# Mamba-2 mixer with a ternary MLP: the product inside a chunk split by columns, softplus operands in PSUM, one addition moved from VectorE to GpSimd

## The chip, the cores and the metric

The kernel runs on one core of one Trainium2 chip. The metric is the device time of one execution, in microseconds. Each core has TensorE (matrix products into PSUM), VectorE, ScalarE and GpSimd (elementwise work; GpSimd reads and writes SBUF only), and SyncE, which issues the DMA transfers here. The engines run by themselves and meet at semaphores.

## The reference

Input x is 1024 tokens by 512. The output is x + layernorm(mixer(layernorm(x))), followed by the same form around a ternary MLP of width 1376. What matters here is the mixer, a Mamba-2 layer with 128 heads of 64 columns, 8 groups, a state of 128 and chunks of 128 tokens:

```python
A_cumsum = jnp.cumsum(Ac, axis=-1)
Lmat = jnp.exp(segment_sum(Ac))
Gm = jnp.einsum('bclhn,bcshn->bclsh', Cch, Bch)
M = Gm * jnp.transpose(Lmat, (0, 2, 3, 4, 1))
Y_diag = jnp.einsum('bclsh,bcshp->bclhp', M, xch)
states = jnp.einsum('bclhn,bclhp->bchpn', B_decay, xch)
Y_off = jnp.einsum('bclhn,bchpn->bclhp', Cch, states) * state_decay[..., None]
y = (Y_diag + Y_off).reshape(Bz, L, H, P) + D_residual
```

Before it: an input projection, a causal convolution of 4 taps with silu on x, B and C, and dt = softplus(dt + dt_bias). After it: an RMS norm over the 8192 columns, a product with silu(gate), and the output projection. All is float32; dt's cumulative sum runs over the 128 tokens of a chunk.

## The kernel before

**Tiling.** The 128 heads are worked in 16 steps of 8 heads (512 columns), two to a group of B and C. Each step goes through the 8 chunks of 128 tokens. One chunk of one step is a *slot*; there are 128, numbered n = 16g + 8·half + c. The loop over g is written for its first and last pass and runs as a hardware loop in between. All engines go through the slots in the same order, each with its own list, written out by hand; nothing is planned by costs.

**Products in three parts.** Projections are made from float32r halves: each operand is split into a high part (ScalarE copies it, L518, L532, L537) and a low part (GpSimd subtracts, `low`, L382), and TensorE multiplies high by high, low by high and high by low (`product`, L957). Products inside the scan (L1072, L1094, L1101) and the transposes are plain float32.

**A slot on TensorE.** In slots c = 0, 1, 3, 4, 6 it begins with a *unit*: 24 products of 512 columns that project one tile of 128 convolution channels for the step that comes next (for the last of them B or C of the next group). It waits for the low half of that unit's weights (`unit_l`) and for the taps of the unit before. Then, or in c = 2, 5, 7 at once: transposes of the slot before's z (they wait for `xtok`, since both use the PSUM bank `p_tr`), the gate product (12 of 512 columns), y between chunks (`p_yoff`, L1072, not in c = 0), the chunk's state (`p_state`, L1094, not in c = 7), the products inside the chunk (`p_ydiag`, L1101, one of 64 columns for each head), the transposes of the next slot's x (L990), B·C where a group begins its 8 chunks (L997, L998), and the output projection of the slot before (12 of 512 columns, L957).

**A slot on VectorE.** The mask's product with B·C (L882, `mmat`), the three taps of the unit (L698), the low part of z (L721), silu of the gate (L901), then L908 (the product between chunks times its decay, into `y`, `yoff_e`), the state's decay (L920), `y + xskip` (L926, `y_sum`), the state's sum (L930), `y + p_ydiag` (L714; in c = 0 `p_ydiag + xskip`, L711), y times gate (L717), the unit's silu (L703) and the sum of the output (L729).

**A slot on GpSimd.** It waits for ScalarE's copy `xtok` and makes `xdec` (L472), `xdt` (L476) and `xskip` (L482, the skip product D·x); it masks the next slot's decay matrix (L422), which the DMA queue has brought; then come the low half of a unit's weights (c = 0, 2, 3, 5, 7; each is for the unit that follows on TensorE), one of four low parts of the next step's gate weights (c = 2 to 5), the output weights' low parts (c = 0) and their scaling (c = 7, L404). `xskip` may be written anew when `skip_added` has seen L926 done.

**A slot on ScalarE.** High halves, square of y, tap 0 of the unit (L522), z's high half (L556), tanh for the gate (L666), tanh of the unit (L528), eight exponentials for the next slot (L544), `xtok` (L549).

**The front part.** Before the first slot the input is normalised and transposed, and units 0 to 6 are projected. Unit 0 is dt: ScalarE makes exp(-|dt|) (L585), VectorE the softplus as a series of 12 steps in two halves (`softplus_step`, L815 to L823, on tiles `a_dt`, `abc`, `gb` in SBUF), then the cumulative sum (`tensor_tensor_scan`, L839). TensorE transposes dt and the sum (L1041, L1044); VectorE copies both out of PSUM (L850, L851) and builds four tables, which go to scratch in DRAM (L327, L331) and back step by step (`load_tabs`, L294 to L298). GpSimd adds the taps of units 1 and 2 meanwhile (L441), VectorE makes those of units 3 to 6 (L698). The first unit of the slots waits for the taps of unit 5.

Of the kernel before, what the change touches and what calls it, by code (L numbers as in the profile page):

```python
# [26 lines left out]
ACT = mybir.ActivationFunctionType  # L27
# [31 lines left out]
POOL_UNITS = 2  # L59
UNIT_SLOTS = [0, 1, 3, 4, 6]  # L60


# [59 lines left out]
def mamba(nc, sem, sb, o):  # L122
# [17 lines left out]
    with inner:  # L140
# [48 lines left out]
        p_acs = psum[:, 4:6, :].rearrange("p b n -> p (b n)").rearrange("p (c h) -> p c h", c=NCH)  # L189

        prod_b = psum[:, 6:8, :].rearrange("p b n -> p (b n)")

# [66 lines left out]

        def skip_added(eng, hs, m, c):  # L260
            if c == 0:
                eng.wait_ge(sem["y"], m + 1)
            else:
                eng.wait_ge(sem["y_sum"], 7 * hs + c)

        def groups(eng, group):
# [17 lines left out]
        def _(sp):  # L284
# [38 lines left out]
            for u in range(PRE, PRE + 2):  # L323
                sp.wait_ge(sem["unit_l"], u - 1)
                load_unit(u, unit_tile(0, 0, u - PRE))
            sp.wait_ge(sem["dtdec"], 1)
            sp.dma_start(tabs_d.rearrange("s p n -> p s n"),  # L327
                         xch[1][:, :, :].rearrange("p a n -> p (a n)").rearrange("p (s n) -> p s n", s=HSTEPS)
                         ).then_inc(sem["tabs_out"], 16)
            sp.wait_ge(sem["e_last"], 1)  # L330
            sp.dma_start(e_last_d.rearrange("s p n -> p s n"),  # L331
                         bc_next[:, 0, :].rearrange("p (s n) -> p s n", s=HSTEPS)).then_inc(sem["tabs_out"], 16)
            load_abc(1, 1, 0)
            sp.wait_ge(sem["tabs_out"], 32)
            load_tabs(0, 0)
            sp.wait_ge(sem["gate_l"], KT)
            sp.dma_start(raw[:, :], w_out[0, :, :]).then_inc(sem["raw_in"], 16)

            def group(g, first, last):
# [34 lines left out]
        def _(pool):  # L374
# [84 lines left out]
            def group(g, first, last):  # L459
                for half in range(2):  # L460
                    for c in range(NCH):
# [16 lines left out]
                        if not start:  # L478
                            skip_added(pool, hs - 1 if c == 0 else hs, n - 1, (c - 1) % NCH)
                        else:  # L480
                            pool.wait_ge(sem["unit_l"], PRE + 1)
# [3 lines left out]
                        if c < NCH - 1 or more:  # L485

                            mask(n + 1, (c + 1) % 2, 8 * g + (8 * half + c + 1) // 2 + 1)
                        s = split_in(c, half, last)
                        if s is not None:
# [22 lines left out]
        def _(act):  # L512
# [66 lines left out]
            for i in range(2):  # L579
                act.wait_ge(sem["unit_ready" if i else "dt_half"], 1)  # L580
                act.activation(half_of(soft, i), half_of(p_prod3, i), ACT.Identity, bias=hcol[:, 0:1]).then_inc(sem["dt_lin"], 1)
                act.wait_ge(sem["dt_lin"], i + 1)
                act.activation(half_of(a_dt, i), half_of(soft, i), ACT.Abs).then_inc(sem["dt_abs"], 1)
                act.wait_ge(sem["dt_abs"], i + 1)
                act.activation(half_of(a_dt, i), half_of(a_dt, i), ACT.Exp, scale=-1.0).then_inc(sem["dt_exp"], 1)  # L585
            unit_high(2, 0, False)
# [107 lines left out]
        def _(dve):  # L694
# [10 lines left out]
            def finish_y(m, c, hs, start):  # L705
                dve.wait_ge(sem["ydiag"], m + 1)
                if c == 0:
                    dve.wait_ge(sem["xskip"], m + 1)
                    if not start:
                        dve.wait_ge(sem["ysq"], m)  # L710
                    dve.tensor_tensor(y[:, :], p_ydiag, xskip[:, :], ALU.add).then_inc(sem["y"], 1)  # L711
                else:
                    dve.wait_ge(sem["y_sum"], 7 * hs + c)
                    dve.tensor_tensor(y[:, :], y[:, :], p_ydiag, ALU.add).then_inc(sem["y"], 1)  # L714
                dve.wait_ge(sem["y"], m + 1)
# [89 lines left out]

            u_half, series = abc[0][:, :, :], abc[1][:, :, :]

            def softplus_step(k, i):
                t, u, r, v = (half_of(ap, i) for ap in (a_dt, u_half, series, soft))
                if k == 0:  # L810
# [33 lines left out]
            def pre_silu(u):  # L844
# [16 lines left out]
            dve.wait_ge(sem["e_tab"], 1)  # L861
            dve.tensor_tensor(acs_t, last_bc, acs_t, ALU.subtract).then_inc(sem["decay_in"], 1)
            pre_silu(4)
            dve.wait_ge(sem["decay"], 1)
            dve.tensor_tensor(tab_stage[:, :, 2, :, :], acs_t.rearrange(by_step, s=HSTEPS),
                              dts.rearrange(by_step, s=HSTEPS), ALU.mult).then_inc(sem["dtdec"], 1)
            pre_taps(5)
# [4 lines left out]
            def group(g, first, last):  # L872
                for half in range(2):
                    for c in range(NCH):
# [35 lines left out]
                        if c < NCH - 1:  # L910
# [6 lines left out]
                            else:  # L917
# [4 lines left out]
                                                  ).then_inc(sem["s_dec"], 1)  # L922
                        if c > 0:
                            dve.wait_ge(sem["xskip"], n + 1)
                            dve.wait_ge(sem["yoff_e"], 7 * hs + c)
                            dve.tensor_tensor(y[:, :], y[:, :], xskip[:, :], ALU.add).then_inc(sem["y_sum"], 1)  # L926
                        if 0 < c < NCH - 1:
# [23 lines left out]
        def _(pe):  # L951
# [97 lines left out]
            def group(g, first, last):  # L1049
                for half in range(2):  # L1050
                    for c in range(NCH):
# [47 lines left out]
                        for h in range(HH):  # L1099
                            hc = slice(h * HEAD_P, (h + 1) * HEAD_P)  # L1100
                            mm = pe.matmul(p_ydiag[:, hc], abc[c % 2][:, h, :], xdt[:, hc], start=True, stop=True)  # L1101
                        mm.then_inc(sem["ydiag"], 1)
# [283 lines left out]
```

## Time and profile before

| | us |
|---|---|
| median of 3 runs | 1991.11 (1990.74 to 1992.73) |
| profiled execution, its own time | 1989.4 |
| its span, first to last instruction | 1987.3 |
| TensorE busy (products) | 1897.3 (95%) |
| TensorE weight loads | 1531.8 (77%) |
| VectorE busy | 1531.7 (77%) |
| GpSimd busy | 1147.8 (58%) |
| ScalarE busy | 988.6 (50%) |

The three stretches of the span are the front part (0 to 107 us), the 128 slots (107 to about 1785 us) and the end with the second norm and the MLP. The mean granted TensorE clock is 0.982 of full speed. PE is TensorE's matmul, PEld its weight load, which may lie beside it; DVE is VectorE, ACT ScalarE, POOL GpSimd. Busy shares are shares of time with at least one instruction under way, so a busy PE is not one at its peak. A float32 product appears as two matmuls and two weight loads.

### The profile page before, as it was taken

Reading aid. Unit: us, or ns where it says so; the run is one execution under the profiler, and the core shown is the slowest. Engines: PE = TensorE matmul, PEld = TensorE weight load, DVE = VectorE, ACT = ScalarE, POOL = GpSimd, SP = SyncE. Lnnn points to the kernel's source line nnn. Section 1 sums busy time; section 2 is a strip of 40 time slices with the busy share of each in tenths; the row PEclk is TensorE's granted clock in tenths of the full one; section 3 lists DMA queues with packets and bytes.
Section 4 is the critical chain, followed back from the end, with each engine's and each line's share of the span. In section 5 each row is a group of like instructions: output and inputs, shape, how many; then the busy total and the mean of one; then the engine's idle time right before and its main releaser. Section 6 shows DMA issues by size and latency. Waiting matters only on the chain. (4 is left out here: it accounts for less than half of the span.)

```text
span 1987.3 us, 29759 instructions
## 1 busy us (share of the span) xinstructions
PE 1897.3 (95%) x9512; PEld 1531.8 (77%) x9512; DVE 1531.7 (77%) x1847; ACT 988.6 (50%) x2216; POOL 1147.8 (58%) x851
## 2 busy tenths in 40 slices
PE   6489999999999999999999999999999999888996
PEld 5368888887878778888788878877888888666885
DVE  7878777778787777778777777687778877795777
ACT  5355545555455555545545455554555555432431
POOL 3575756656656665665756656556665665732533
PEclk9799999999999999999999999999999999988998
DMA  3331222221222222222212221222122222201211
GB/s 105 106 98 70 83 65 78 80 78 43 85 75 84 64 80 80 75 73 69 85 64 79 80 78 44 83 75 85 64 75 83 75 68 77 94 22 54 69 43 43
DMA packets 55530, 145.54 MB, mean 73 GB/s; under 512 B 11841, under 2 KB 17089, under 8 KB 51266
## 3 DMA queue, kind: packets, MB, share of 16 engines
q1 hardware_dynamic: 55362, 143.46, 21.7%
q8 instruction: 86, 1.41, 0.3%
q14 instruction: 82, 0.67, 0.1%
HBM read 138.19 MB, written 5.25 MB: 72 GB/s over the span
## 5 line engine op out<-in xcount | busy, mean ns | idle before, releaser
L698 DVE SCALAR_TENSOR_TENSOR xch<-psum,cw,xch 128x1023 f32<-128x1023 f32 x180 | 229.7, 1276 | 222.4 <-ACT xch L522 222.3
L544 ACT ACTIVATE abc<-abc,tabs 128x128 f32<-128x128 f32 x1024 | 312.8, 388 | 53.3 <-POOL abc L422 52.3
L1101 PEld LDWEIGHTS psum<-xdt,abc 128*128 128x128 f32 x2048 | 250.7, 193 | 67.9 <-issue 51.4
L472 POOL TENSOR_TENSOR xdec<-xtok,tabs 128x512 f32<-128x512 f32 x112 | 153.3, 1369 | 246.4 <-ACT xtok L549 232.1
L476 POOL TENSOR_TENSOR xdt<-xtok,tabs 128x512 f32<-128x512 f32 x128 | 202.8, 1584 | 159.1 <-ACT xtok L549 159.1
L957 PE MATMUL psum<-xt_h,unit_wh 128*128 128x512 f32 x656 | 259.1, 395 | 20.4 <-DVE bc L698 12.4
L957 PE MATMUL psum<-xt_l,unit_wh 128*128 128x512 f32 x656 | 257.1, 392 | 0.0
L957 PE MATMUL psum<-xt_h,unit_wl 128*128 128x512 f32 x656 | 256.8, 391 | 0.0
L1101 PE MATMUL psum<-xdt,abc 128*128 128x64 f32 x2048 | 245.8, 274 | 10.6 <-DVE abc L882 10.6
L882 DVE TENSOR_TENSOR abc<-abc,gb 128x1024 f32<-128x1024 f32 x128 | 183.7, 1435 | 41.6 <-ACT gb L552 20.1
L957 PE MATMUL psum<-out_wh,zt_h 128*128 128x512 f32 x512 | 214.0, 418 | 0.0
L957 PE MATMUL psum<-gate_wh,xt_h 128*128 128x512 f32 x512 | 212.0, 414 | 0.7 <-ACT gb L552 0.7
L957 PE MATMUL psum<-out_wl,zt_h 128*128 128x512 f32 x512 | 202.7, 396 | 0.0
L957 PE MATMUL psum<-out_wh,zt_l 128*128 128x512 f32 x512 | 202.6, 396 | 0.0
L957 PE MATMUL psum<-gate_wl,xt_h 128*128 128x512 f32 x512 | 201.7, 394 | 0.0
L957 PE MATMUL psum<-gate_wh,xt_l 128*128 128x512 f32 x512 | 199.2, 389 | 0.0
L522 ACT ACTIVATE xch<-psum,cw 128x1024 f32<-128x1024 f32 x64 | 77.3, 1208 | 204.8 <-PE psum L957 204.8
L482 POOL TENSOR_TENSOR xskip<-xtok,dskip 128x512 f32<-128x512 f32 x128 | 178.5, 1394 | 0.0
L666 ACT ACTIVATE zg<-psum 128x512 f32<-128x512 f32 x128 | 76.4, 597 | 203.9 <-PE psum L957 203.9
L382 POOL TENSOR_TENSOR out_wl<-raw,out_wh 128x512 fp32r<-128x512 f32 x64 | 93.4, 1490 | 134.9 <-ACT out_wh L537 134.9
L957 PEld LDWEIGHTS psum<-xt_h,unit_wh 128*128 128x128 f32 x656 | 124.3, 189 | 49.8 <-issue 19.8
L382 POOL TENSOR_TENSOR gate_wl<-raw,gate_wh 128x512 fp32r<-128x512 f32 x64 | 98.0, 1533 | 110.5 <-ACT gate_wh L532 110.5
(172 smaller groups left out, 4192.7 us busy)
## 6 DMA issues: line engine op xcount, KB each, us to landing
abc<-acs_scratch SPq DMA_DIRECT2D x128, 512.0 KB, 3.7
unit_raw<-w_unit SPq DMA_DIRECT2D x79, 256.0 KB, 2.7
raw<-w_out SPq DMA_DIRECT2D x16, 1026.0 KB, 6.4
raw<-w_gate SPq DMA_DIRECT2D x16, 1024.0 KB, 4.8
f_raw<-w_unit SPq DMA_DIRECT2D x20, 256.0 KB, 2.6
down_raw<-w_down SPq DMA_DIRECT2D x11, 256.0 KB, 2.8
acc<-x SPq DMA_DIRECT2D x2, 1024.0 KB, 6.7
tables_scratch<-xch SPq DMA_DIRECT2D x1, 2048.0 KB, 7.7
```

What stands on the lines that cost most here:

```text
L382: pool.tensor_tensor(dst, src, high.bitcast(F32), ALU.subtract).then_inc(sem[done], 1)
L472: pool.tensor_tensor(heads(xdec[:, :]), heads(xtok[:, :]), per_head(tb[:, 2, c, :]), ALU.mult).then_inc(sem["xdec"], 1)
L476: pool.tensor_tensor(heads(xdt[:, :]), heads(xtok[:, :]), per_head(tb[:, 3, c, :]), ALU.mult).then_inc(sem["xdt"], 1)
L482: pool.tensor_tensor(heads(xskip[:, :]), heads(xtok[:, :]), per_head(dskip[half][:, :]), ALU.mult).then_inc(sem["xskip"], 1)
L522: act.activation(dst, prod, ACT.Identity, bias=w[:, 4:5], scale=w[:, 3:4]).then_inc(sem[done], 1)
L544: last = act.activation(abc[c % 2][:, h, :], abc[c % 2][:, h, :], ACT.Exp, bias=tabs[half][:, 0, c, h:h + 1])
L666: act.activation(zg[:, :], p_gate, ACT.Tanh, scale=0.5).then_inc(sem["gate_tanh"], 1)
L698: dve.scalar_tensor_tensor(dst[:, j:TOK], prod[:, 0:TOK - j], w[:, 3 - j:4 - j], dst[:, j:TOK], ALU.mult, ALU.add).then_inc(sem["tap"], 1)
L882: dve.tensor_tensor(abc[c % 2][:, :, :], abc[c % 2][:, :, :], gb[:, c, 0, :].unsqueeze(1).to_broadcast([128, HH, CHUNK]), ALU.mult).then_i ...
L957: mm = pe.matmul(dst, a, b, start=(i == 0), stop=(i == n - 1))
L1101: mm = pe.matmul(p_ydiag[:, hc], abc[c % 2][:, h, :], xdt[:, hc], start=True, stop=True)
```

## The change

Five edits. (1) Each product inside the chunk is made as two, for the output's rows 0 to 63 and 64 to 127, each with the 64 columns of weights that belong to it. (2) The softplus works with t and u in PSUM (`p_exp`, `p_half`) in place of SBUF; its running value r and the result stay in SBUF. (3) The last two tables are computed from PSUM (`p_acs`, `p_dt`) and no longer from the SBUF copies. (4) The first step's tables are copied from where they are built to `tabs[0]`, without the way over scratch; the copies to scratch are issued later, and SyncE waits for them at the end of the front part. (5) In slots with c > 0 GpSimd adds `y` (the decayed product between chunks) to `xskip`, behind the mask; VectorE then always makes `y = p_ydiag + xskip`. `xskip` may be written anew once y of the slot before is made.

```diff
+COL_TILES = (slice(0, 64), slice(64, 128))
...
+        p_half = psum[:, 2:4, :].rearrange("p b n -> p (b n)").rearrange("p (c l) -> p c l", c=NCH)
+        p_exp = psum[:, 4:6, :].rearrange("p b n -> p (b n)").rearrange("p (c l) -> p c l", c=NCH)
...
+            sp.dma_start(dskip[0][:, :], d_skip[bass.ds(0, HH)].partition_broadcast(128)).then_inc(sem["tab_in0"], 16)
             sp.wait_ge(sem["dtdec"], 1)
+            sp.dma_start(tabs[0][:, 0:4, :, :].rearrange("p k c h -> p (k c h)"),
+                         tab_stage[:, 0, :, :, :].rearrange("p k c h -> p (k c h)")).then_inc(sem["tab_in0"], 16)
+            sp.wait_ge(sem["e_last"], 1)
+            sp.dma_start(tabs[0][:, 4, :, :].rearrange("p c h -> p (c h)"),
+                         e_stage[:, 0, :, :].rearrange("p c h -> p (c h)")).then_inc(sem["tab_in0"], 16)
+            load_abc(1, 1, 0)
             sp.dma_start(tabs_d.rearrange("s p n -> p s n"),
...
-            sp.wait_ge(sem["e_last"], 1)
             sp.dma_start(e_last_d.rearrange("s p n -> p s n"),
...
-            load_abc(1, 1, 0)
-            sp.wait_ge(sem["tabs_out"], 32)
-            load_tabs(0, 0)
             sp.wait_ge(sem["gate_l"], KT)
             sp.dma_start(raw[:, :], w_out[0, :, :]).then_inc(sem["raw_in"], 16)
+            sp.wait_ge(sem["tabs_out"], 32)
...
                         if not start:
-                            skip_added(pool, hs - 1 if c == 0 else hs, n - 1, (c - 1) % NCH)
+                            pool.wait_ge(sem["y"], n)
...
                             mask(n + 1, (c + 1) % 2, 8 * g + (8 * half + c + 1) // 2 + 1)
+                        if c > 0:
+                            pool.wait_ge(sem["xskip"], n + 1)
+                            pool.wait_ge(sem["yoff_e"], 7 * hs + c)
+                            pool.tensor_tensor(xskip[:, :], xskip[:, :], y[:, :], ALU.add).then_inc(sem["y_sum"], 1)
...
-                act.activation(half_of(a_dt, i), half_of(a_dt, i), ACT.Exp, scale=-1.0).then_inc(sem["dt_exp"], 1)
+                act.activation(half_of(p_exp, i), half_of(a_dt, i), ACT.Exp, scale=-1.0).then_inc(sem["dt_exp"], 1)
...
-                    dve.tensor_tensor(y[:, :], p_ydiag, xskip[:, :], ALU.add).then_inc(sem["y"], 1)
                 else:
                     dve.wait_ge(sem["y_sum"], 7 * hs + c)
-                    dve.tensor_tensor(y[:, :], y[:, :], p_ydiag, ALU.add).then_inc(sem["y"], 1)
+                dve.tensor_tensor(y[:, :], p_ydiag, xskip[:, :], ALU.add).then_inc(sem["y"], 1)
...
-            u_half, series = abc[0][:, :, :], abc[1][:, :, :]
+            series = abc[1][:, :, :]
...
-                t, u, r, v = (half_of(ap, i) for ap in (a_dt, u_half, series, soft))
+                t, u, r, v = (half_of(ap, i) for ap in (p_exp, p_half, series, soft))
...
-            dve.tensor_tensor(acs_t, last_bc, acs_t, ALU.subtract).then_inc(sem["decay_in"], 1)
+            dve.tensor_tensor(acs_t, last_bc, p_acs, ALU.subtract).then_inc(sem["decay_in"], 1)
...
-                              dts.rearrange(by_step, s=HSTEPS), ALU.mult).then_inc(sem["dtdec"], 1)
+                              p_dt.rearrange(by_step, s=HSTEPS), ALU.mult).then_inc(sem["dtdec"], 1)
...
-                        if c > 0:
-                            dve.wait_ge(sem["xskip"], n + 1)
-                            dve.wait_ge(sem["yoff_e"], 7 * hs + c)
-                            dve.tensor_tensor(y[:, :], y[:, :], xskip[:, :], ALU.add).then_inc(sem["y_sum"], 1)
...
                         for h in range(HH):
                             hc = slice(h * HEAD_P, (h + 1) * HEAD_P)
-                            mm = pe.matmul(p_ydiag[:, hc], abc[c % 2][:, h, :], xdt[:, hc], start=True, stop=True)
+                            for rows in COL_TILES:
+                                mm = pe.matmul(p_ydiag[rows, hc], abc[c % 2][:, h, rows], xdt[:, hc], start=True, stop=True)
```

## Rows read from the trace of the kernel before

**Rows 1.** The page's part 1: busy time, share of the span, instructions.
```profile
PE 1897.3 (95%) x9512; PEld 1531.8 (77%) x9512; DVE 1531.7 (77%) x1847; ACT 988.6 (50%) x2216; POOL 1147.8 (58%) x851
```
**Rows 2.** By stretch: from:to, length, busy of each engine, clock, DMA.
```profile
0.00:107.00 107.00, 63.59 (x263) 50.42 (x263) 83.91 (x93) 48.10 (x66) 48.92 (x34) 0.87 0.34 109
107.00:1785.00 1678.00, 1657.69 (x8502) 1337.99 (x8502) 1303.19 (x1560) 876.15 (x2063) 1025.79 (x766) 1.00 0.22 74
```
**Rows 3.** Waits of TensorE: total us, times, longest.
```profile
PE psum L1041 <- DVE abc L839: 12.9, 1, 12.9
...
PE psum L957 <- DVE bc L698: 12.4, 1, 12.4
```
**Rows 4.** Groups by line and form: busy us, mean ns, idle before.
```profile
L1101 PEld LDWEIGHTS psum<-xdt,abc 128*128 128x128 f32 x2048 | 250.7, 193 | 67.9 <-issue 51.4 <-DVE abc L882 14.6
```
**Rows 5.** Time order of TensorE in slot 5: start us, length us, instruction.
```profile
812.06 1.02 PE L1094 MATMUL psum<-xdec,gb 128*128 128x512 f32 x2
812.93 1.89 PE L1101 MATMUL psum<-xdt,abc 128*128 128x64 f32 x16
814.65 0.60 PE L990 MATMUL psum<-ident,xch 128*128 128x128 f32 x4
```
**Rows 6.** Groups by line and form, VectorE and GpSimd additions.
```profile
L926 DVE TENSOR_TENSOR y<-y,xskip 128x512 f32<-128x512 f32 x112 | 115.5, 1031 | 2.6 <-POOL xskip L482 0.9
...
L1216 POOL TENSOR_TENSOR acc<-acc,xch 128x512 f32<-128x512 f32 x8 | 10.2, 1281 | 19.4 <-DVE acc L1296 19.4
```
**Rows 7.** Time order of slot 5 to the start of slot 6's unit.
```profile
813.18 1.09 POOL L422 TENSOR_SCALAR_AFFINE_SELECT abc<-abc 128x1024 f32<-128x1024 f32 x1
814.24 1.71 POOL L382 TENSOR_TENSOR unit_wl<-unit_raw,unit_wh 128x512 fp32r<-128x512 f32 x1
...
813.50 0.68 DVE L908 TENSOR_TENSOR y<-psum,tabs 128x512 f32<-128x512 f32 x1
...
818.22 0.40 PE L957 MATMUL psum<-xt_h,unit_wh 128*128 128x512 f32 x1
```
**Rows 8.** Time order of slot 7 to the start of slot 0's unit.
```profile
839.37 0.68 DVE L908 TENSOR_TENSOR y<-psum,tabs 128x512 f32<-128x512 f32 x1
...
842.91 0.39 PE L957 MATMUL psum<-xt_h,unit_wh 128*128 128x512 f32 x1
```
**Rows 9.** Time order of slot 3 to the start of slot 4's unit.
```profile
888.13 1.28 POOL L382 TENSOR_TENSOR unit_wl<-unit_raw,unit_wh 128x512 fp32r<-128x512 f32 x1
...
894.60 0.68 DVE L908 TENSOR_TENSOR y<-psum,tabs 128x512 f32<-128x512 f32 x1
...
897.91 0.39 PE L957 MATMUL psum<-xt_h,unit_wh 128*128 128x512 f32 x1
```
**Rows 10.** Time order of VectorE in the front part.
```profile
33.27 6.00 DVE L819 SCALAR_TENSOR_TENSOR abc<-abc 128x512 f32<-128x512 f32 x8
39.20 2.90 DVE L821 SCALAR_TENSOR_TENSOR abc<-abc,gb 128x512 f32<-128x512 f32 x1
...
46.10 6.96 DVE L819 SCALAR_TENSOR_TENSOR abc<-abc 128x512 f32<-128x512 f32 x3
...
55.50 2.37 DVE L823 SCALAR_TENSOR_TENSOR gb<-gb,abc 128x512 f32<-128x512 f32 x1
...
59.70 4.51 DVE L839 TENSOR_TENSOR_SCAN abc<-xdt,gb 128x128 f32<-128x128 f32 x8
64.14 3.89 DVE L698 SCALAR_TENSOR_TENSOR xch<-acc,cw,xch 128x1023 f32<-128x1023 f32 x3
...
72.72 7.18 DVE L698 SCALAR_TENSOR_TENSOR xch<-bc_next,cw,xch 128x1023 f32<-128x1023 f32 x3
79.83 2.28 DVE L862 TENSOR_TENSOR gb<-abc,gb 128x1024 f32<-128x1024 f32 x1
```
**Rows 11.** Time order of the first slot's start: ScalarE's xtok, GpSimd's xdec.
```profile
100.86 0.60 ACT L549 ACTIVATE xtok<-psum 128x512 f32<-128x512 f32 x1 [2.01 <-PE psum L990]
...
102.65 1.04 POOL L472 TENSOR_TENSOR xdec<-xtok,tabs 128x512 f32<-128x512 f32 x1 [13.94 <-DMA dskip<-d_skip]
```

More of the change, by code:

```diff
@@ L258, in p_fin @@
             return psum[:, k % 2 if k < NCH // 2 else 4 + k % 2, :]
[L260 to L264, printed above, removed]
         def groups(eng, group):
```

## The prediction

> **What bounds the kernel now.** I read the page's busy row first, then the split by stretch, then TensorE's waits, then single slots of the time order. TensorE is busy 95% of the span [rows 1]. By stretch [rows 2] it is busy 1657.7 of the 1678 us in which the 128 slots run, at full granted clock, and only 63.6 of the 107 us before them. So in the slots the kernel is as long as TensorE's list of products, and ahead of them something else sets the time. Two of TensorE's three long waits lie behind the first normalised input and name it [rows 3]: 12.9 us for VectorE's scan and 12.4 us for VectorE's taps of line 698. The chain that ended last is of no use here: it covers only the final stage. Three parts of the change are priced below: the split products, the front part, and the addition that moves to GpSimd.
>
> **The split product.** A slot's eight products inside the chunk are 16 passes (each float32 product is two: 2048 passes in 128 slots), with a weight load of 128 columns of 193 ns each [rows 4]. In the time order the 16 start at 812.93 and the transposes behind them at 814.65 [rows 5]: 1.72 us, 108 ns a pass, and the weight loads of a slot fill the same stretch. A pass moves only 64 columns. The plain 512-column float32 product of L1094 starts at 812.06 and is succeeded at 812.93, two passes of 435 ns for 512 columns each, so 64 columns are worth about 54 ns: the stage is paced by its weight loads, not by its streaming. After the change there are 32 passes a slot, each with a load of 64 columns, in two halves of the array's columns. The trace shows no product on half the columns, so the price is bounded from both sides. If loads and passes of the two halves run beside each other, a pair costs what one half's load costs, half of 108 ns: 16 x 54 ns = 0.86 us, a gain of 0.86 us a slot. If each pass costs what a pass costs now, whatever its columns, it is 32 x 108 ns = 3.46 us, a loss of 1.73 us a slot. In between lie halves that take turns at 54 ns each: 1.73 us, no gain. I take pairs that overlap, with 0.26 us lost at entering and leaving (between nothing and the two exposed weight loads, 0.39 us, of rows 4): 1.12 us, a gain s = 0.6 us a slot. All 128 of them would be 77 us.
>
> The Trainium skill, "TensorEngine Tiling (Array Packing)", Key Properties, says both that tiles load weights and multiply in parallel, and that a change of tiling mode drains the engine. The first half of the sentence gives the s above, the second is rival 2. "TensorE: Matmul & The Clock Gate", Part 3, says that a weight load overlaps a running matmul only where the row groups differ, and the two halves here share all rows; by that alone load and pass would add up, 32 x (54 + 54) ns = 3.46 us. This trace shows 16 loads and 16 passes with the same rows in 1.72 us [rows 5], so as a general rule it does not hold here.
>
> **The addition on GpSimd.** VectorE loses L926, 112 additions of 1031 ns mean [rows 6]; L714 becomes what L711 is for slot 0, one operand in PSUM and one in SBUF as before. VectorE isn't the limit, so that alone is worth nothing. GpSimd gains 112 additions of two SBUF operands; the nearest row is its own L1216, 1281 ns [rows 6]: 143 us more on an engine busy 1026 of 1678 us [rows 2]. Not its sum but its order counts. The new addition stands behind the mask of the next slot, waits for VectorE's L908, and ahead of the low half of the next unit's weights (L382), which TensorE's next unit needs. Where that was early, it now is not. Also behind it are the low halves of the gate weights (wanted only in the next step of 8 slots) and the three products of xtok of the next slot. Those come no later while the addition ends before xtok does. I work through the three kinds of slot that are followed by a unit.
>
> Slot 5 (and 2) [rows 7]: mask done 814.27, L908 done 814.18; addition 1.27 us to 815.6; then the low half, 1.28 us undisturbed [rows 9] and 1.71 us beside a VectorE operation with two SBUF operands, to 816.9 or 817.4. The unit began at 818.22. So slots 4 and 5 together can gain at most 0.8 us (1.3 undisturbed), though TensorE's list shrinks by 2s = 1.2. (The transposes of z in slot 5 wait for ScalarE's xtok, a bound of the same kind that I leave inside this one.) I take 0.8.
>
> Slot 7 [rows 8]: L908 starts at 839.37, done 840.05, some 0.4 us earlier after the change as it hangs on the gate product; addition to 840.9, low half to 842.2 or 842.7, the unit began at 842.91. Gain for slots 6 and 7 together 0.2 to 0.7: I take 0.4. The scaling of the output weights moves back behind it; what waits for it is a step's first out_high, a whole slot later.
>
> Slot 3 [rows 9]: here L908 comes late because it stands behind three taps; its start is 894.60, done 895.28. The low half, done at 889.41 before, can now start only after the addition: 895.28 + 1.27 + 0.2 for the state's decay beside it = 896.75, and ends at 898.0 to 898.5. The unit began at 897.91. Whatever s is, this place loses 0.1 to 0.6 us; I take 0.3. Slot 0 has no addition and gains s. Sum for 8 slots, with slots 1 and 2 like 4 and 5: 0.8 + 0.8 + 0.4 - 0.3 + 0.6 = 2.3 us, times 16 steps = 37 us. Without the queue on GpSimd it would be 77, so I expect half of the gain to be lost there as waits of TensorE for L382 of up to a microsecond.
>
> **The front part.** VectorE's softplus ran beside GpSimd's tap additions. The steps before them cost 0.75 us each (6.00 for 8), those beside them 2.90 and 2.32 each (6.96 for 3) [rows 10]. L908, with an operand in PSUM, keeps its 0.68 us in all slots [rows 7 to 9]. Now t and u lie in PSUM, so all steps but the last read one operand of SBUF. From 39.20: six steps at 0.65 to 0.7 and the two L823, both operands still in SBUF, at 1.8 and 2.4: 8.1 us in place of 18.7 (39.20 to 57.87), 10.5 less. Part goes back: the eight scans (4.51 us) and the taps L698 x3 (3.89 us) now run beside GpSimd's additions; the same three taps cost 7.18 us where they did so. So up to 3 us for the taps and 0 to 2 for the scans: 7 us are left where the taps end. L862 and L865, 2.28 us each, take one operand from PSUM: 1.3 us each, as a 1024-column tap undisturbed (3.89 for three), 2 less. The tables and the decays go straight into place: GpSimd's first xdec ended its 13.9 us wait at 102.65 on the last of the tables [rows 11], 1.2 us behind the xtok that it also needs (101.46): up to 1.2 us less, 1 in the sum. Behind the moved issues on SyncE stand the two big copies to scratch; first reader is slot 0's tap, some 5 us away, and the load of the output weights now goes ahead of them. Together 7 + 2 + 1 = 10 us; bounds 5 and 14. TensorE's wait for the scan would shrink from 12.9 to about 3 us and move nothing else of its own, as it then waits for the taps, earlier by the same.
>
> **The sum.** Against the profiled execution, 1989.4 us around a span of 1987.3: 1989.4 - 37 - 10 = 1942. The median of the runs is 1.7 us above it, so 1944; I say 1945.
>
> **Rivals.** 1. The split does nothing: the two halves take turns, since the loads together bring as many columns as before. For it: the stage is paced by loads now [rows 5]. Against: only that two halves of an array can each have a load under way. Then TensorE gains nothing in the slots, slot 3 still loses 0.3 x 16 = 5 us, the front gains 10: 1985, just beyond or within what can be told from no change.
> 2. Slower: changing between whole and half array lets a weight load be hidden no more, at the first split pass and at the first transpose behind the last. Price 2 x 0.193 = 0.39 us [rows 4] a slot with halves that take turns: 128 x 0.39 = 50 us, less 10: 2030. It decides from 10/128 = 0.08 us a slot on. Its far end, each pass at 108 ns, is +221 us, 2200. For it: an array refilled in another shape cannot load ahead. Against: with overlapping halves the same price would still leave a gain.
> 3. GpSimd's queue holds nothing up, because the addition and the low half run undisturbed and the unit's start moves with TensorE: 77 (s = 0.6) to 110 us (s = 0.86) less, with the front 1902 to 1869. Against: rows 7 to 9, where the arithmetic of slot 3 leaves no gain at all.
>
> **How the numbers follow.** The forecast 0.52 (its own range 1925 to 1968: s from 0.35 to 0.86, the front from 5 to 14, contention or none), rival 1 0.18, rival 2 0.17, rival 3 0.13. A measurement here can tell 0.2%, 4 us, from no change. Faster: 0.52 + 0.13 + 0.11 of rival 1 = 0.76; same 0.07; slower 0.17. The range takes in rival 1 and the near half of rival 3, and leaves out most of rival 2: 1900 to 2000.
>
> **What would show it.** In the slots: L1101 to the transposes in about 1.1 us (0.9: rival 3's upper case; 1.7: rival 1; 2.1 or more: rival 2). New waits of TensorE for POOL's unit_wl L382, largest after slot 3, some 40 to 60 us in all; if there are none while the stage is short, rival 3. In the front: L819 and L821 under 0.75 us each, the scan's end near 54 to 56, the first split pass near 97. L908 still at 0.68. The forecast is wrong if the split stage stays at 1.7 us, or if the loop shortens by much more than 37 us.

## The result, and the profile after

The changed kernel takes 1971.37 us (median of 4 runs, 1967.96 to 1973.28) against 1990.92 before: a ratio of 0.9899, 95% interval 0.9882 to 0.9916. It is faster by 19.6 us, where 46 were forecast; it lies in the stated range, with less than half of the gain.

The profile's page of the changed kernel (span 1966.2 us), part 1, answers to [rows 1]:

```profile
PE 1854.4 (94%) x11560; PEld 1416.8 (72%) x11560; DVE 1459.7 (74%) x1735; ACT 990.0 (50%) x2216; POOL 1307.0 (66%) x963
```

TensorE has 2048 passes more and is busy 43 us less; GpSimd is busy 159 us more, VectorE 72 us less. By stretch (from:to, length, busy of PE, PEld, DVE, ACT, POOL, clock, DMA), against [rows 2]:

```profile
0.00:97.00 97.00, 60.95 (x253) 48.98 (x254) 75.19 (x91) 45.87 (x64) 42.70 (x33) 0.89 0.38 121
97.00:1765.00 1668.00, 1619.73 (x10559) 1226.27 (x10559) 1239.71 (x1448) 879.84 (x2066) 1188.94 (x876) 0.99 0.22 74
```

TensorE was idle 20 of 1678 us in the slots; now it is idle 48 of 1668. The split itself did what it was to do. Time order of TensorE in a slot, against [rows 5]:

```profile
798.73 1.02 PE L1094 MATMUL psum<-xdec,gb 128*128 128x512 f32 x2
799.69 1.15 PE L1102 MATMUL psum<-xdt,abc 128*64 128x64 f32 x32
800.77 0.66 PE L990 MATMUL psum<-ident,xch 128*128 128x128 f32 x4
```

The stage went from 1.72 to 1.08 us (799.69 to 800.77), the product ahead of it from 0.87 to 0.96; the transposes behind it take 0.49 to the next start, 0.05 more than before (table below, without slot 15). The waits of TensorE in the slots (total us, times, longest) say where the gain went:

```profile
PE psum L957 <- POOL unit_wl L383: 14.5, 33, 0.8
PE psum L1102 <- DVE abc L886: 9.3, 3, 3.6
PE psum L1003 <- DVE zg L721: 5.9, 15, 1.0
PE psum L1003 <- ACT xtok L554: 5.4, 13, 1.9
PE psum L997 <- DVE zg L905: 4.5, 7, 0.7
```

These rows undercount: a pass's end is modelled, so a wait shows only where it outlasts the pass before. The wait for `unit_wl` is 14.5 us here, and some 34 us by the starts below (3.41 and 0.88 us in 16 slots). What one stage costs is better read from starts. The table takes each stage of TensorE from its start to the start of the next one, in the time order, averaged over slots 16 to 111, and gives the difference to the kernel before, summed over 16 slots (two steps). A wait lies in the row of the stage ahead of it.

```
us in 16 slots, against before        changed  split only  split+front  addition only  low half first
products inside the chunk (split)      -10.35      -10.36       -10.35          +0.02          -10.36
state product (way into the split)      +1.27       +1.28        +1.28          -0.03           +1.28
transposes of x (way out of it)         +1.52       +1.38        +1.37          +0.16           +1.52
gate and z's transposes                 +0.34       +0.56        +0.53          +0.04           +0.34
product between chunks (wait for z's)   +2.22       +1.31        +1.34          +0.23           +2.21
output projection (wait for the unit)   +3.41       +0.10        +0.09          +0.88           +0.03
unit (its first pass after a wait)      +0.88       +0.08        +0.07          +0.43           +0.08
sum (with B*C, under 0.05)              -0.70       -5.64        -5.62          +1.71           -4.88
```

In the middle of the loop the changed kernel gains 0.70 us in 16 slots, 6 us in all; over all 128 slots, from the first product inside a chunk to the last, 11.6 us (106.83 to 1781.67 before, 100.22 to 1763.42 after). The front part gives 6.6 us up to that first product.

### The profile page after: what moved, and what is told of

Same layout as the page of the kernel before. It is cut to its first block and busy times, and to the rows that moved or that the text cites. A ratio compares the mean times of both kernels' runs of the same rounds, so it can differ in the third digit from the quotient of the medians.

```text
span 1966.2 us, 33844 instructions
## 1 busy us (share of the span) xinstructions
PE 1854.4 (94%) x11560; PEld 1416.8 (72%) x11560; DVE 1459.7 (74%) x1735; ACT 990.0 (50%) x2216; POOL 1307.0 (66%) x963
## 5 line engine op out<-in xcount | busy, mean ns | idle before, releaser
L492 POOL TENSOR_TENSOR xskip<-xskip,y 128x512 f32<-128x512 f32 x112 | 178.7, 1595 | 310.1 <-DVE y L912 309.1
L957 PE MATMUL psum<-xt_h,unit_wh 128*128 128x512 f32 x656 | 263.3, 401 | 31.3 <-POOL unit_wl L383 14.6
L886 DVE TENSOR_TENSOR abc<-abc,gb 128x1024 f32<-128x1024 f32 x128 | 189.3, 1479 | 41.9 <-ACT gb L557 20.4
L473 POOL TENSOR_TENSOR xdec<-xtok,tabs 128x512 f32<-128x512 f32 x112 | 185.6, 1658 | 44.6 <-ACT xtok L554 44.4
L477 POOL TENSOR_TENSOR xdt<-xtok,tabs 128x512 f32<-128x512 f32 x128 | 191.7, 1498 | 23.8 <-ACT xtok L554 23.8
L1102 PEld LDWEIGHTS psum<-xdt,abc 128*64 128x64 f32 x4096 | 132.0, 139 | 102.5 <-issue 79.6
L1102 PE MATMUL psum<-xdt,abc 128*64 128x64 f32 x4096 | 149.8, 227 | 11.6 <-DVE abc L886 11.5
L483 POOL TENSOR_TENSOR xskip<-xtok,dskip 128x512 f32<-128x512 f32 x128 | 157.5, 1231 | 0.0
L423 POOL TENSOR_SCALAR_AFFINE_SELECT abc<-abc 128x1024 f32<-128x1024 f32 x128 | 150.8, 1178 | 2.5 <-DMA abc<-acs_scratch 2.2
```

What stands on the lines that cost most here:

```text
L423: pool.affine_select(out=a, in_=a, compare_op=ALU.is_ge, fill=BIG, base=0, pattern=[[0, HH], [1, CHUNK]], channel_multiplier=-1).then_inc( ...
L473: pool.tensor_tensor(heads(xdec[:, :]), heads(xtok[:, :]), per_head(tb[:, 2, c, :]), ALU.mult).then_inc(sem["xdec"], 1)
L477: pool.tensor_tensor(heads(xdt[:, :]), heads(xtok[:, :]), per_head(tb[:, 3, c, :]), ALU.mult).then_inc(sem["xdt"], 1)
L483: pool.tensor_tensor(heads(xskip[:, :]), heads(xtok[:, :]), per_head(dskip[half][:, :]), ALU.mult).then_inc(sem["xskip"], 1)
L492: pool.tensor_tensor(xskip[:, :], xskip[:, :], y[:, :], ALU.add).then_inc(sem["y_sum"], 1)
L886: dve.tensor_tensor(abc[c % 2][:, :, :], abc[c % 2][:, :, :], gb[:, c, 0, :].unsqueeze(1).to_broadcast([128, HH, CHUNK]), ALU.mult).then_i ...
```

## The experiments

All start from one of the two kernels. Each ratio is to the kernel before as measured beside that variant, with a median of 1987 to 1990 us. Differences between variants are taken from the medians; by the ratios, which allow for that spread, they can be some 3 us smaller (33 for the 36 us of experiment 3, 27 for the 30 of experiment 5).

**1 to 4. The parts by themselves.** The question: is the split's gain eaten by the addition on GpSimd (theory A), or would VectorE and ScalarE have held TensorE anyway (theory B)?

Split alone: the kernel before with this edit.

```diff
+COL_TILES = (slice(0, 64), slice(64, 128))
...
-                            mm = pe.matmul(p_ydiag[:, hc], abc[c % 2][:, h, :], xdt[:, hc], start=True, stop=True)
+                            for rows in COL_TILES:
+                                mm = pe.matmul(p_ydiag[rows, hc], abc[c % 2][:, h, rows], xdt[:, hc], start=True, stop=True)
```

> The kernel before with edit 1 alone. In the changed kernel the split stage takes 1.08 us in place of 1.73, and 0.14 us go at entering and leaving it, so TensorE's list is 0.5 us shorter a slot. Theory A (the moved addition ate it): with the addition on VectorE nearly all of it shows, 64 us less, 1925 to 1935. Theory B (VectorE and ScalarE pace the slots as soon as TensorE's list is shorter, whoever adds): TensorE waits for xtok and z as in the changed kernel, and the gain is 14 to 25 us, 1966 to 1977.

Measured 1942.07 us, ratio 0.9766 (0.9750 to 0.9783): 46 us less, between the two theories and nearer to A. The slots are 46.5 us shorter. The stage gains 0.65 x 128 = 83 us, the way in and out takes some 0.14 x 128 = 18 of them, and the rest stands in the table's first five rows: z's transposes wait (1.31), and in slot 15 B·C waits behind VectorE's copy of B and C (0.57 of the 1.38 at the transposes of x).

Addition alone: the kernel before with edit 5.

> The kernel before with edit 5 alone, products not split. Theory A: slot 3 waits for the low half of the unit's weights, and slots 2 and 5 a little; with TensorE's list unshortened the waits are smaller than in the changed kernel (45 us there): slower by 3 to 25 us. Theory B: no change within 4 us.

Measured 2000.36 us, ratio 1.0055 (1.0038 to 1.0072): slower by 12 us, as A has it. The table's fourth column has it at the output projection and the unit, that is at the wait for `unit_wl`. Per slot: +0.20 in slot 3 and +0.52 in slot 11 (slot 3 of the second step) at the projection, and 0.13 more at the unit behind either.

The changed kernel with the addition back on VectorE (edits 1 to 4):

```diff
-                            pool.tensor_tensor(xskip[:, :], xskip[:, :], y[:, :], ALU.add).then_inc(sem["y_sum"], 1)
...
+                            dve.tensor_tensor(y[:, :], y[:, :], xskip[:, :], ALU.add).then_inc(sem["y_sum"], 1)
```

> The changed kernel with the addition back on VectorE, where it was before. Theory A: 64 us from the slots and 7 from the front, 1918 to 1930, faster than the changed kernel by 40 us or more. Theory B: within 10 us of the changed kernel's 1971.

Measured 1935.56 us, ratio 0.9734 (0.9717 to 0.9751), 36 us less than the changed kernel and some 6 above what A expected. So the moved addition costs 12 us by itself and 36 where the split has taken TensorE's slack. A holds; of B, some 18 us of the split's net 65 (0.51 x 128) are lost whoever adds.

Front part alone: edits 2, 3 and 4.

> The kernel before with edits 2, 3 and 4 alone. The first product inside a chunk began 6.6 us earlier in the changed kernel; both theories say 5 to 8 us less, 1983 to 1986, and no change in the slots.

Measured 1980.25 us, ratio 0.9958 (0.9942 to 0.9975): 8.3 us less than the 1988.51 measured beside it, where 5 to 8 were expected. The parts alone give -46 + 12 - 8 = -42, the whole -20; the 22 between them are the interplay of split and addition.

**5. Which part of the addition costs.** On GpSimd, in the changed kernel, the low half goes ahead of the addition:

```diff
                             mask(n + 1, (c + 1) % 2, 8 * g + (8 * half + c + 1) // 2 + 1)
-                        if c > 0:
-                            pool.wait_ge(sem["xskip"], n + 1)
-                            pool.wait_ge(sem["yoff_e"], 7 * hs + c)
-                            pool.tensor_tensor(xskip[:, :], xskip[:, :], y[:, :], ALU.add).then_inc(sem["y_sum"], 1)
                         s = split_in(c, half, last)
                         if s is not None:
                             gs, hf = norm_half(g, s[0])
                             unit_low(unit_no(gs, hf, s[1]), unit_buf(hf, s[1]), None)
+                        if c > 0:
+                            pool.wait_ge(sem["xskip"], n + 1)
+                            pool.wait_ge(sem["yoff_e"], 7 * hs + c)
+                            pool.tensor_tensor(xskip[:, :], xskip[:, :], y[:, :], ALU.add).then_inc(sem["y_sum"], 1)
```

> The changed kernel with one order swapped on GpSimd: in slots 2, 3, 5 and 7 the low half of the unit's weights is made ahead of the new addition. Theory A1 (what the addition costs is the low half queued behind it): TensorE's waits ahead of units go, and with them about 32 us: 1936 to 1945. Theory A2 (the cost is that y and so z come later, as VectorE must wait for GpSimd's sum): y comes 1.3 us later still in those slots, so no gain or a loss, 1968 to 1990.

Measured 1940.91 us, ratio 0.9762 (0.9746 to 0.9778): 30 us less than the changed kernel, by an order alone. TensorE's waits in the slots no longer have a row for `unit_wl`, and those of z's transposes stay:

```profile
PE psum L1003 <- DVE zg L721: 5.9, 15, 1.0
PE psum L1003 <- ACT xtok L554: 5.3, 13, 1.9
```

So 30 of the 36 us are the low half queued behind the addition (A1). That the addition, and y with it, now comes behind the low half in those four slots costs nothing that the table shows (2.22 and 2.21). The 5 us left to the kernel with the addition on VectorE are z, which comes later in slots 2, 5 and 7 (2.21 against 1.34).

**6 and 8. What makes the split stage short.** In both the addition is back on VectorE. First the same passes in another order:

```diff
-                        for h in range(HH):
-                            hc = slice(h * HEAD_P, (h + 1) * HEAD_P)
-                            for rows in COL_TILES:
+                        for rows in COL_TILES:
+                            for h in range(HH):
+                                hc = slice(h * HEAD_P, (h + 1) * HEAD_P)
                                 mm = pe.matmul(p_ydiag[rows, hc], abc[c % 2][:, h, rows], xdt[:, hc], start=True, stop=True)
```

> The changed kernel with the addition back on VectorE, and the 32 passes of a slot issued in another order: first all heads on output rows 0 to 63, then all heads on rows 64 to 127. If the short stage (1.08 us) comes from a load of one half lying beside load and pass of the other, neighbours now sit on the same half and it takes 32 x 54 ns = 1.73 us, 83 us more than the alternating order: about 2015. If it comes from something else in the 64-column loads, the stage stays at 1.1 us and the time at 1936.

Measured 2007.19 us, ratio 1.0098 (1.0080 to 1.0115), slower than before. The stage in TensorE's time order:

```profile
809.66 1.90 PE L1109 MATMUL psum<-xdt,abc 128*64 128x64 f32 x32
811.49 0.66 PE L997 MATMUL psum<-ident,xch 128*128 128x128 f32 x4
```

1.83 us, 57 ns a pass: the gain is gone, and the way in and out is paid all the same. What makes the stage short is that neighbouring passes sit on different halves; a pass of half the columns takes about half of the 108 ns, but as there are twice as many, that alone brings nothing. The time rose by 72 us and not by 83 as expected: with the longer list z's transposes no longer wait (0.00 in 16 slots at the product between chunks, where it was 1.34).

Then four parts of 32 columns:

```diff
-COL_TILES = (slice(0, 64), slice(64, 128))
+COL_TILES = tuple(slice(i, i + 32) for i in range(0, 128, 32))
```

> The changed kernel with the addition back on VectorE, and each product in four parts of 32 columns. If the stage is paced by weight loads that lie beside each other, four parts shorten it below 1.08 us, to 0.6 to 0.9, and the time falls by 20 us or more if nothing else holds, to 1915. If it is paced by the number of passes (1.08 us for 32 is 34 ns each), 64 passes take 2.2 us and the time rises by 110 to 140 us, to about 2060.

Measured 1931.76 us, ratio 0.9717 (0.9701 to 0.9734), 4 us less than with halves, with intervals that overlap. Both expectations failed:

```profile
809.38 1.10 PE L1109 MATMUL psum<-xdt,abc 128*32 128x64 f32 x64
810.41 0.66 PE L997 MATMUL psum<-ident,xch 128*128 128x128 f32 x4
```

64 passes take 1.03 us, 16 ns each. So neither the number of passes nor the load's length paces it any more: one pass of each part, two or four that together fill the array, costs 64 to 68 ns. Which limit that is (64 columns streamed would be 54 ns by [rows 5]) was not settled.

**7. The scans.** Addition on VectorE, and the ones that the scan multiplies by moved to PSUM:

```diff
-            dve.memset(xdt[:, 0:CHUNK], 1.0).then_inc(sem["dt_a"], 1)
+            dve.memset(p_half[:, 0, :], 1.0).then_inc(sem["dt_a"], 1)
...
-                dve.tensor_tensor_scan(cum[:, c, :], xdt[:, 0:CHUNK], a_dt[:, c, :], 0.0,
+                dve.tensor_tensor_scan(cum[:, c, :], p_half[:, 0, :], a_dt[:, c, :], 0.0,
```

> The changed kernel with the addition back on VectorE, and the scans' constant factor (ones) read from PSUM in place of SBUF. The eight scans took 12.37 us in the changed kernel and 4.51 before, when no GpSimd addition ran beside them. Theory: two SBUF operands are what makes them long; with one they take 4.5 to 6 us and the front part ends 3 to 7 us earlier, 1929 to 1933 (the taps behind them then stand beside GpSimd and give some back). Rival: the scan is slowed by GpSimd whatever it reads, no change from 1936.

Measured 1933.03 us, ratio 0.9727 (0.9710 to 0.9745). Against 0.9734 the intervals overlap, so the time doesn't settle it; the trace does. VectorE's time order:

```profile
47.81 2.62 DVE L846 TENSOR_TENSOR_SCAN abc<-psum,gb 128x128 f32<-128x128 f32 x8
50.35 7.69 DVE L705 SCALAR_TENSOR_TENSOR xch<-acc,cw,xch 128x1023 f32<-128x1023 f32 x3
```

The eight scans take 2.62 us in place of 12.37 in the changed kernel, less than the 4.51 of before too. The taps behind them now stand beside GpSimd's additions and take 7.69 in place of 3.89, so 6 of 10 us remain: the first product inside a chunk begins at 94.54, against 101.11 with the scans' ones in SBUF. The medians differ by 2.5 us only; in the six traces with the same front part and the addition on either engine (experiments 3, 5, 6, 8 and 9, and the changed kernel) that product begins between 98.75 and 102.61, so what the scans are worth in time is known to a few us.

**9 and 10. Against the wait for xtok.** On ScalarE the copy to xtok goes ahead of the exponentials:

```diff
+                            act.wait_ge(sem["xskip"], n + 1)
+                            act.wait_ge(sem["mmat"], n + 1)
+                            tok_copies(n + 1, g2, h2 % 2, (c + 1) % NCH)
                             decays(n + 1, (c + 1) % NCH, h2 % 2, g2)
...
-                            act.wait_ge(sem["xskip"], n + 1)
-                            act.wait_ge(sem["mmat"], n + 1)
-                            tok_copies(n + 1, g2, h2 % 2, (c + 1) % NCH)
```

> The changed kernel with the addition back on VectorE, and on ScalarE the copy to xtok issued ahead of the eight exponentials of the next slot in place of behind them (2.44 us). In the split kernels TensorE's transposes of z wait in slots 2, 5 and 7 for xtok: 1.3 us over 16 slots behind L1072 and some at the transposes. Theory (the copy's place behind the exponentials sets xtok): these waits go, 8 to 13 us less than the 1936 with the addition on VectorE: 1923 to 1928. Rival (z itself is as late): 1932 to 1936.

Measured 1970.44 us, ratio 0.9902 (0.9886 to 0.9919): 35 us slower than without the swap. Waits of TensorE in the slots:

```profile
PE psum L1009 <- DVE zg L723: 20.1, 39, 0.7
PE psum L1108 <- DVE abc L888: 17.5, 16, 3.3
```

The wait for xtok is gone, and two others are larger than it was: z (20.1 us, 39 times, it had been 1.2, twice), and the masked matrix for the products inside the chunk, late by 0.85 us in slot 7 of each step. ScalarE now stands idle ahead of the copy until TensorE's transposes are done, 105.5 us in 54 waits where it was 3.6 in 2, and its exponentials come behind that. Both theories failed.

The same swap in the changed kernel itself:

> The changed kernel itself, addition on GpSimd ahead of the low half, with the same swap on ScalarE. GpSimd's chain from xtok to the mask then ends some 2.4 us earlier, but the addition still waits for VectorE's L908, which doesn't move. Theory (the addition is held by L908, and the low half by it): TensorE's waits ahead of units stay and only those for xtok can go; 1962 to 1971. Rival (the chain xtok, three products, mask, addition sets the low half in slots 2 and 5): waits at units shrink too, 1950 to 1960.

Measured 1978.21 us, ratio 0.9941 (0.9925 to 0.9958), slower than the changed kernel by 7, and outside what either theory expected. By place each has its part. In slots 3 and 11 the wait for the low half stays at 0.70 and 1.03 us: there VectorE's L912 holds the addition, as the first theory has it. In slots 2, 5, 10 and 13 it falls from 1.22 us in sum to 0.54: there GpSimd's own list from xtok to the mask held it, as the rival has it, until L912 comes last there too or nearly so. What the swap costs is the masked matrix again, 0.6 us in slot 7 of each step.

**11 and 12. Together.** 

> What gave or should give something, together: front part in PSUM with the scans' ones there, products in four parts of 32 columns, addition on VectorE, xtok ahead of the exponentials. From 1936: 3 for the scans, 4 for the quarters, 8 to 13 for xtok, 1916 to 1922; if z is late whatever xtok does, 1929.

Measured 1963.51 us, ratio 0.9868 (0.9852 to 0.9885): the swap's loss is in it too. Without it:

> Front part in PSUM with the scans' ones there too, products in four parts of 32 columns, addition on VectorE, ScalarE's order as in the changed kernel. The two gains lie in different stretches and should add: 1936 less 2.5 to 6 for the scans less 4 for the quarters, 1926 to 1930. If it is above 1932, one takes the other's place.

Measured 1929.47 us, ratio 0.9697 (0.9682 to 0.9712), inside the 1926 to 1930 expected if the two gains add, though its interval overlaps those of either alone. This version is 42 us ahead of the changed kernel and 61 ahead of the kernel before.

## Why the prediction was right or wrong

**The sign** was right, the size was not: 46 us forecast, 19.6 measured. The split product was right to a tenth of a microsecond a slot, and the queue on GpSimd was named. What failed is the sum over eight slots that the queue was worked into, 2.3 us or 37 in all, where 11.6 were measured from the first product inside a chunk to the last: its bounds for slots 4 to 7 and 1 to 2 were read in one kind of step and used for both, and they took GpSimd's mask to be done as early as before.

**The split product** was taken at 1.12 us a slot with the way in and out, and measured at 1.08 and 0.14 more beside it. Net 0.51 in place of 0.6 (table, first three rows, without slot 15's wait). In the forecast's sum that term stands only in slot 0, so it is 2 to 3 us of the miss. Rival 1 (halves that take turns) is what experiment 6 shows when the order is wrong. Rival 2's price was measured at 0.09 us on the way in and 0.05 on the way out, not 0.39. The Trainium skill, "TensorEngine Tiling (Array Packing)", Key Properties, names the drain that rival 2 rested on; the traces agree that a change of shape costs, with those 0.14 us. Its other half, that tiles load and multiply in parallel, agrees with 1.08 against 1.83 us. The Trainium skill, "TensorE: Matmul & The Clock Gate", Part 3, has a weight load overlap a running product only for other rows; here the halves share all rows, and a pair takes 68 ns where load and pass of each in turn would be 216 (an estimate, from the prediction's 54 for either), so the measurement decides against it.

**The addition's place in GpSimd's queue.** This is the step that failed. Forecast for 8 slots were 0.8 (slots 4 and 5), 0.4 (6 and 7), 0.8 (1 and 2), -0.3 (3) and 0.6 (0). The same table taken slot by slot gives as gains, for the first step of a group, 0.30, 0.32, 0.72, -0.30 and 0.47; for the second step -0.39, -0.24, 0.08, -0.63 and 0.37. Of the 31 us between the forecast's 37 and the table's rate (0.70 in 16 slots), 25 lie in the second steps. Two things were mis-sized, and a third goes on beside them.

First, one step stood for both. The rows for slots 5 and 7 were of a first step, where TensorE also has B·C to do, 0.25 us a slot and 0.33 with what it adds to the transposes ahead of it; in a second step it has not. The traces show what that does. From the unit before to the unit that follows slot 2, 3 or 5, TensorE took 25.87, 15.67 and 25.85 us in a first step of the kernel before, and 25.22, 15.33 and 25.17 in a second. In the changed kernel it takes 25.15, 15.97 and 25.54 in a first step and 25.14, 15.96 and 25.57 in a second (means over slots 16 to 111). TensorE's own list no longer matters there: GpSimd's queue, with what it waits for, gives both steps the same length, and the second step, which was the shorter one, had that much less to gain. With the split alone the wait for z's transposes is 0.04 us in slot 2 and 0.39 in slot 10, and with the addition alone the loss is 0.20 in slot 3 and 0.52 in slot 11. Had the bound for slots 4 and 5 been read in a second step too, it would have been some 0.7 us lower there, 0.1 in place of 0.8. In slots 14 and 15 it is another wait: already with the split alone they gain 0.01, as B·C of the next group waits in slot 15 behind the copy of B and C, which the forecast put at nothing.

Second, GpSimd's queue ran later than it was taken. Time order of GpSimd, VectorE and TensorE in slot 5 (first step), against [rows 7]:

```profile
800.35 1.09 POOL L423 TENSOR_SCALAR_AFFINE_SELECT abc<-abc 128x1024 f32<-128x1024 f32 x1
801.40 1.73 POOL L492 TENSOR_TENSOR xskip<-xskip,y 128x512 f32<-128x512 f32 x1
803.10 1.30 POOL L383 TENSOR_TENSOR unit_wl<-unit_raw,unit_wh 128x512 fp32r<-128x512 f32 x1
...
800.17 0.68 DVE L912 TENSOR_TENSOR y<-psum,tabs 128x512 f32<-128x512 f32 x1
...
804.53 0.49 PE L957 MATMUL psum<-xt_h,unit_wh 128*128 128x512 f32 x1
```

Mask, addition and low half follow each other without a gap, and the unit starts 0.13 us behind the low half; L912 had ended 0.55 us before the addition began. The addition takes 1.73 us and not 1.27, the low half 1.30 and not 1.71; the sum, 3.03 us against 2.98, came out right by luck. What failed in this place is the mask's time, which the forecast took over unchanged: measured from the unit of slot 4, the mask ends at 22.45 us where it had been 21.89 (means over slots 16 to 111), of which 0.4 is the product `xdec`, 2.12 us long in place of 1.69. That leaves 0.30 us of the 0.8 for slots 4 and 5. Why `xdec` runs longer was not settled.

In slot 3 it is L912 that comes last. Time order in slot 3 (second step), against [rows 9]:

```profile
881.07 1.60 POOL L492 TENSOR_TENSOR xskip<-xskip,y 128x512 f32<-128x512 f32 x1 [6.37 <-DVE y L912]
882.64 1.28 POOL L383 TENSOR_TENSOR unit_wl<-unit_raw,unit_wh 128x512 fp32r<-128x512 f32 x1
...
880.24 0.68 DVE L912 TENSOR_TENSOR y<-psum,tabs 128x512 f32<-128x512 f32 x1
...
882.78 0.69 DVE L718 TENSOR_TENSOR y<-psum,xskip 128x512 f32<-128x512 f32 x1 [0.54 <-POOL xskip L492]
...
884.05 0.50 PE L957 MATMUL psum<-xt_h,unit_wh 128*128 128x512 f32 x1 [0.85 <-POOL unit_wl L383]
```

It is the forecast's picture: GpSimd idle for 6.37 us, then L912, the addition, the low half, and TensorE waiting. But from L912's start to the unit's it takes 3.81 us, where before the unit began 3.31 us behind L908; the addition is 1.60 (mean over 112: 1.595), and VectorE's L924 with two SBUF operands stands beside it.

Third, z. The forecast put the wait of z's transposes inside the bound of the low half. Where that bound holds TensorE anyway it costs nothing more, but it is a wait of its own and stays when the low half no longer holds (2.21 us in 16 slots in experiment 5): y must now wait for GpSimd's sum (74.0 us of VectorE's time in 112 waits), and z behind y. Of 2.22 us in 16 slots 1.31 were there without the addition, 0.9 come from it, 7 us in all, which is about what experiment 5 still lacks to the kernel with the addition on VectorE. Time order of TensorE at the start of a slot 5:

```profile
794.28 1.02 PE L1072 MATMUL psum<-state,bc 128*128 128x512 f32 x2
795.51 0.63 PE L1003 MATMUL psum<-ident,zg 128*128 128x128 f32 x4 [0.20 <-DVE zg L721]
```

From 794.28 to 795.51 is 1.23 us for a product of 0.86.

What was to show this step came in part: the waits of TensorE for the low half are largest after slot 3, as said, but 34 us by the starts and 14.5 by the wait rows, not 40 to 60. Rival 3 (the queue holds nothing up) would have given 1902 to 1869; experiment 5 shows what was right in it: the addition can nearly be hidden on GpSimd, if the low half goes first.

**The front part** was forecast at 10 us; alone it gave 8, and the first product inside a chunk came 6.6 us earlier. VectorE's time order, against [rows 10]:

```profile
37.86 0.68 DVE L825 SCALAR_TENSOR_TENSOR abc<-abc,psum 128x512 f32<-128x512 f32 x1
...
41.67 2.12 DVE L823 SCALAR_TENSOR_TENSOR abc<-abc,psum 128x512 f32<-128x512 f32 x3
...
44.55 0.86 DVE L827 SCALAR_TENSOR_TENSOR gb<-gb,abc 128x512 f32<-128x512 f32 x1
...
47.99 12.37 DVE L843 TENSOR_TENSOR_SCAN abc<-xdt,gb 128x128 f32<-128x128 f32 x8
60.28 3.89 DVE L703 SCALAR_TENSOR_TENSOR xch<-acc,cw,xch 128x1023 f32<-128x1023 f32 x3
...
74.85 1.22 DVE L866 TENSOR_TENSOR gb<-abc,psum 128x1024 f32<-128x1024 f32 x1
```

The steps with a PSUM operand are 0.68 to 0.71 us, near the forecast's 0.65 to 0.7, and the softplus ends at 45.4, 12.5 us earlier (10.5 forecast). The part that goes back was taken at 3 us for the taps and 0 to 2 for the scans; it was 7.9 for the scans (12.37 against 4.51) and nothing for the taps, which now begin after GpSimd's additions have ended. So the scans end at 60.4, where 54 to 56 was forecast, and the first split pass starts at 100.22, not near 97; TensorE's wait for the scan is 9.8 us, not 3. The two table products fell from 2.28 to 1.22 us, and the first xdec begins at 94.52, waiting for xtok and no longer for the tables: both as forecast.

## What to carry to other kernels

Splitting a small float32 product by output rows shortened a stage that was paced by weight loads, once neighbouring passes used different columns of the array; entering and leaving that shape had a price of its own. Before an operation is given to an idle engine, write out what stands behind its wait in that engine's order and put first what the bounding engine needs: here the order of two instructions was worth 30 us, the engine of the addition another 5. Take the slack from every kind of pass through the loop, not from the one that was looked at; where the list of the bounding engine differs, so does what it can give. And when an operation joins a queue, take the times of its neighbours as they will be then, not as they were: here the addition ran 0.3 to 0.5 us longer than priced, and a product ahead of it 0.4 us longer than before.

## What the runs showed of the hardware

- A float32 product of 128 by 128 by 64, two passes: 216 ns as one (1.73 us for eight), 135 ns as two products of 64 output rows in turn, 229 ns with all products of one half ahead of all of the other, 129 ns as four products of 32.
- Changing between whole and half array: 0.09 us more at the stage ahead, 0.05 us more at the stage behind.
- Eight scans of 128 columns on VectorE: 12.37 us with two SBUF operands beside GpSimd's operations, 4.51 with them beside its first 2 us only, 2.62 with one operand in PSUM beside them.
